# 64-wide attention: batch steps placed anew, the output in halves, and a quad's row sums from two additions that TensorE joins in PSUM

## Time and profile before

| | us |
|---|---|
| median of 3 runs (5639.06 to 5645.49) | 5644.86 |
| profiled execution | 5641.47 |
| its span | 5639.6 |
| TensorE busy (matmul) | 4575.4 (81%) |
| VectorE busy | 3741.0 (66%) |
| ScalarE busy | 3418.5 (61%) |
| GpSimd busy | 1389.8 (25%) |
| scores' exponentials of this stage, ScalarE, 512 | 545.5, idle before 159.0 |
| weighted values of this stage, TensorE | 486.0, idle before 62.3 |
| additions of row sums into `sums_wide`, VectorE, 256 | 312.7, idle before 15.0 |

### The profile page before, as it was taken

One profiled execution on the slowest core, in us unless ns is written; L12 is line 12 of the kernel. 1 busy time (PEld: TensorE's weight loads), 2 busy tenths in 40 slices (PEclk: granted clock), 3 DMA queues, 4 the chain that ended last, 5 costly groups with the idle time before them and its releaser, 6 DMA issues. The chain is left out here.

```text
span 5639.6 us, 96980 instructions
## 1 busy us (share of the span) xinstructions
PE 4575.4 (81%) x30964; PEld 2298.6 (41%) x31060; DVE 3741.0 (66%) x7483; ACT 3418.5 (61%) x5445; POOL 1389.8 (25%) x1406
## 2 busy tenths in 40 slices
PE   6999869478888967958888576788888888988758
PEld 2222359434444437922222254333333333333335
DVE  5443464477777766467777762777877887787671
ACT  5999755435555545548888523666665766666423
POOL 1101047423434406722333055000000000000037
PEclk9999979779999988979999788899999999999978
DMA  3222221313323313242222324000000000000123
GB/s 86 67 56 61 58 55 49 77 47 99 90 88 94 87 51 66 49 100 52 61 58 54 86 47 91 1 1 0 0 0 0 0 0 0 0 0 0 40 61 56
DMA packets 228306, 266.49 MB, mean 47 GB/s; under 512 B 36906, under 2 KB 194442, under 8 KB 221640
## 3 DMA queue, kind: packets, MB, share of 16 engines
q1 hardware_dynamic: 184468, 195.51, 13.0%
q0 software_dynamic: 43520, 66.97, 6.6%
HBM read 164.90 MB, written 96.65 MB: 46 GB/s over the span
## 5 line engine op out<-in xcount | busy, mean ns | idle before, releaser
L4022 ACT ACTIVATE prob_wide<-slot_wide,peak_wide 128x1024 f32<-128x1024 f32 x512 | 545.5, 1126 | 159.0 <-PE slot_wide L3894 159.0
L2184 ACT ACTIVATE prob_decay<-slot_decay 128x640 f32<-128x640 f32 x512 | 358.9, 706 | 342.9 <-PE slot_decay L2031 341.8
L3300 POOL DMA_INDIRECT xg_choice_b<-xn_rows_choice_b,ids_choice_b x64 | 61.3, 958 | 1952.0 <-DVE ids_choice_b L3570 1933.1
L2518 DVE TENSOR_TENSOR slot_decay<-slot_decay,dtab_decay 128x512 f32<-128x512 f32 (+3 forms) x1024 | 454.2, 494 | 128.0 <-PE slot_decay L2010 108.1
L3910 PE MATMUL obank_wide<-prob_wide,v_wide 128*64 128x512 f32 x2048 | 486.0, 618 | 62.3 <-DVE zT_wide L4182 44.5
L1000 ACT ACTIVATE prob_rms<-slot_rms 128x1024 f32<-128x1024 f32 x512 | 503.7, 1088 | 53.9 <-PE slot_rms L834 51.5
L1000 ACT ACTIVATE prob_relative<-slot_relative 128x1024 f32<-128x1024 f32 x512 | 497.6, 1046 | 40.2 <-PE slot_relative L834 38.6
L1373 DVE TENSOR_TENSOR prob_relative<-prob_relative,rtab_relative 128x1024 f32<-128x1024 f32 (+1 forms) x256 | 395.1, 1549 | 134.8 <-ACT prob_relative L1000 126.6
L3894 PE MATMUL slot_wide<-qT_wide,kT_wide 64*128 64x512 f16 x3072 | 387.5, 380 | 32.8 <-ACT prob_wide L4022 28.6
L4168 DVE TENSOR_TENSOR sums_wide<-sums_wide,prob_wide 128x1024 f32<-128x1024 f32 x256 | 312.7, 1222 | 15.0
L858 PE MATMUL obank_relative<-prob_relative,vaug_relative 128*32 128x512 f32 x2048 | 276.2, 612 | 39.8 <-DVE prob_relative L1373 38.2
(11 more groups left out here) (894 smaller groups left out, 10274.1 us busy)
## 6 DMA issues: line engine op xcount, KB each, us to landing
scratch_decay<-parts_decay SPq DMA_DIRECT2D x192, 128.0 KB, 2.4
qst_decay<-scratch_decay SPq DMA_DIRECT2D x128, 128.0 KB
scratch_rms<-parts_rms SPq DMA_DIRECT2D x96, 128.0 KB
kst_rms<-scratch_rms POOLq DMA_DIRECT2D x96, 128.0 KB, 5.5
kst_decay<-scratch_decay SPq DMA_DIRECT2D x192, 64.0 KB
kin_decay<-scratch_decay SPq DMA_DIRECT2D x192, 64.0 KB
scratch_relative<-parts_relative SPq DMA_DIRECT2D x96, 128.0 KB
kst_relative<-scratch_relative POOLq DMA_DIRECT2D x96, 128.0 KB, 6.2
```

What stands on the lines that cost most here:

```text
L2184: nc.scalar.activation(prob[:, Q % 2, j, 0:c1 - c0], slot[:, u % 3, c0:c1], ACT.Exp).then_inc(exp_done, 1)
L2518: last = nc.vector.tensor_tensor(sl, sl, dtab[:, h, 0:m], ALU.mult)
L4022: nc.scalar.activation(prob[:, Q % 2, u % 4, :], slot[:, u % 2, :], ACT.Exp, scale=peak[:, 1:2]).then_inc(exp_done, 1)
```

```diff
--- before.py
+++ after.py
@@ -3639,13 +3639,15 @@
         q_high, k_high = sem("q_high"), sem("k_high")
         x_high, w_high, w_low = sem("x_high"), sem("w_high"), sem("w_low")
         heads_turned, heads_scaled, v_scaled = sem("heads_turned"), sem("heads_scaled"), sem("v_scaled")
-        v_filled, v_low, v_high = sem("v_filled"), sem("v_low"), sem("v_high")
+        v_filled, v_kept = sem("v_filled"), sem("v_kept")
         s_filled, exp_done, r_done, z_ready = sem("s_filled"), sem("exp_done"), sem("r_done"), sem("z_ready")
         summed = sem("wide_summed")
         root_in, ln_done, root_out = sem("root_in"), sem("ln_done"), sem("root_out")
         x_first, x_second, x_rest = sem("x_first"), sem("x_second"), sem("x_rest")
         r_logged, r_guessed = sem("r_logged"), sem("r_guessed")
         y_filled, x_updated, dve_step = sem("y_filled"), sem("x_updated"), sem("dve_step")
+        spread_in, spread_ln, spread_out = sem("spread_in"), sem("spread_ln"), sem("spread_out")
+        x_biased = sem("x_biased")
 
 
         raw = prob[:].rearrange("p a b c -> p (a b c)")
@@ -3660,27 +3662,25 @@
                  (all_scales[0], rows(A[w["qs"]].rearrange("h o d -> (h o d)"))),
                  (all_scales[1], rows(A[w["ks"]].rearrange("h o d -> (h o d)")))]
 
-        HALVES_AT = {(1, "C"): (0, 0), (2, "A"): (0, 1), (2, "B"): (1, 0), (2, "C"): (1, 1), (3, "A"): (2, 0),
-                     (3, "B"): (2, 1), (3, "C"): (3, 0), (4, "A"): (3, 1)}
-        NORMS_AT = {(2, "C"): 0, (3, "A"): 1, (3, "C"): 2, (4, "B"): 3}
-        TURNS_AT = {(5, "B"): 0, (5, "C"): 1, (6, "A"): 2, (6, "B"): 3, (6, "C"): 4, (7, "A"): 5, (7, "B"): 6, (7, "C"): 7}
+        HALVES_AT = {(1, "A"): (0, 0), (1, "B"): (0, 1), (1, "C"): (1, 0), (2, "A"): (1, 1), (2, "C"): (2, 0),
+                     (3, "A"): (2, 1), (3, "B"): (3, 0), (3, "C"): (3, 1)}
+        NORMS_AT = {(1, "C"): 0, (2, "B"): 1, (3, "B"): 2, (4, "A"): 3}
+        TURNS_AT = {(4, "B"): 0, (4, "C"): 1, (5, "A"): 2, (5, "C"): 3, (6, "A"): 4, (6, "C"): 5, (7, "A"): 6, (7, "C"): 7}
+        VALUES_AT = {(0, "B"): (0, 1), (0, "C"): (2, 3)}
+        HALF = C // 2
 
         def bench_steps(Q, place, prev, nxt):
             if Q == 0 and place == "A" and not prev:
                 for c in range(FIRST_TURNS, C):
                     yield "TURN", c, 0
-            if Q == 0 and place == "B":
-                yield "V", 0
-            if Q == 0 and place == "C":
-                yield "V", 1
-                yield "V", 2
-            if Q == 1 and place == "A":
-                yield "V", 3
-            if Q == 1 and place == "B":
-                if nxt:
-                    yield "TURN_X",
-                if prev:
-                    yield "Y",
+            for t in VALUES_AT.get((Q, place), ()):
+                yield "V", t
+            if nxt and Q == 0 and place == "C":
+                yield "TURN_X",
+            if prev and Q == 1 and place == "B":
+                yield "Y", 1
+            if Q == 6 and place == "B":
+                yield "Y", 0
             if nxt and (Q, place) in HALVES_AT:
                 yield "QK", *HALVES_AT[Q, place]
             if nxt and (Q, place) in TURNS_AT:
@@ -3705,27 +3705,28 @@
                 yield from bench_steps(Q, "A", prev, nxt)
                 if nxt and Q == 0:
                     yield "LN_STATS",
-                yield "SUM", Q, 0
                 yield from norm_steps(Q, "A", nxt)
                 if pv:
                     yield "PV", (Q - 1) % C
                     yield "R", (Q - 1) % C
+                if nxt and Q == 0:
+                    yield "LN_ROOT",
+                    yield "LN_ROWS",
                 yield from bench_steps(Q, "B", prev, nxt)
                 yield "S", 4 * Q + 2
                 yield "S", 4 * Q + 3
                 if pv:
                     yield "Z", (Q - 1) % C
-                if nxt and Q == 0:
-                    yield "LN_ROWS",
+                yield "SUM", Q, 0
                 yield from norm_steps(Q, "B", nxt)
                 yield from bench_steps(Q, "C", prev, nxt)
                 yield "SUM", Q, 1
-                yield "SUM", Q, 2
                 yield from norm_steps(Q, "C", nxt)
 
         def first_part():
             yield "START",
             yield "LN_STATS",
+            yield "LN_ROOT",
             yield "LN_ROWS",
             yield "TURN_X",
             for t in range(TPB):
@@ -3826,6 +3827,8 @@
                             drained = FIRST_TURNS
                         user[0] = (q_turned, drained)
                         user[1] = (k_turned, drained)
+                        if at_start(b, NB):
+                            user[1] = (x_updated, 2 * NB - 1)
                     if step == "TURN_X":
                         pe.wait_ge(xn_ready, n + 1)
                         bench_free(0)
@@ -3868,7 +3871,7 @@
                                                         start=(k == 0), stop=(k == len(PRODUCTS) - 1),
                                                         skip_group_check=True)
                             last.then_inc(v_filled, 1)
-                            user[j] = ((v_low, v_high)[j], b * TPB + (t + 1))
+                            user[j] = (v_kept, b * (2 * TPB) + (2 * t + j + 1))
                     if step == "TURN":
                         c, later = a
                         m = n if later else b
@@ -3901,8 +3904,7 @@
                         c = b if Q < C - 1 else o
                         pe.wait_ge(exp_done, c * UNITS + 4 * (Q + 1))
                         if Q == 0:
-                            pe.wait_ge(v_low, (c + 1) * TPB)
-                            pe.wait_ge(v_high, (c + 1) * TPB)
+                            pe.wait_ge(v_kept, (c + 1) * (2 * TPB))
                         if not (at_start(c, 0) and Q == 0):
                             pe.wait_ge(z_ready, c * C + Q)
                         for kb in range(TPB):
@@ -3917,20 +3919,24 @@
                         pe.wait_ge(summed, c * C + (Q + 1))
                         if not (at_start(c, 0) and Q == 0):
                             pe.wait_ge(z_ready, c * C + Q)
-                        for hh in range(2):
-                            last = nc.tensor.matmul(rbank[W * hh:W * hh + W, :], ones[:],
-                                                    sums[:, Q % 2, hh * S:(hh + 1) * S],
-                                                    start=True, stop=True, skip_group_check=True)
+                        for pair in range(2):
+                            for hh in range(2):
+                                last = nc.tensor.matmul(rbank[W * hh:W * hh + W, :], ones[:],
+                                                        sums[:, pair, hh * S:(hh + 1) * S],
+                                                        start=(pair == 0), stop=(pair == 1), skip_group_check=True)
                         last.then_inc(r_done, 1)
                     if step == "Y":
-                        pe.wait_ge(z_ready, (o + 1) * C)
+                        part = a[0]
+                        m = o if part else b
+                        pe.wait_ge(z_ready, m * C + (part + 1) * HALF)
                         bench_free(1)
                         for t in range(TPB):
-                            for c in range(C):
+                            for c in range(part * HALF, (part + 1) * HALF):
                                 last = nc.tensor.matmul(bench[:, 1, t * D:(t + 1) * D], zT[:, c, t * P:(t + 1) * P],
-                                                        woT[:, c, :], start=(c == 0), stop=(c == C - 1))
+                                                        woT[:, c, :], start=(c == part * HALF),
+                                                        stop=(c == (part + 1) * HALF - 1))
                         last.then_inc(y_filled, 1)
-                        user[1] = (x_updated, o + 1)
+                        user[1] = (x_updated, m * 2 + (part + 1))
                 pe.wait_ge(first_loaded, 16 * len(first_loads))
                 pe.wait_ge(heads_turned, 1)
                 nc.tensor.transpose(rbank[0:2 * C, 0:P], largest[:, 2, 0:2 * C], ident[:]).then_inc(setup_pe, 1)
@@ -3979,6 +3985,14 @@
                         act.wait_ge(setup_dve, 2)
                         nc.scalar.activation(kw[:], obank[:, 0:C], ACT.Copy, scale=kinv[:, 0:1]).then_inc(setup_act, 1)
                         act.wait_ge(setup_act, 3)
+                    if step == "LN_ROOT":
+                        act.wait_ge(spread_in, n + 1)
+                        nc.scalar.activation(stats[:, :, 9], stats[:, :, 8], ACT.Ln).then_inc(spread_ln, 1)
+                        act.wait_ge(spread_ln, n + 1)
+                        nc.scalar.activation(stats[:, :, 9], stats[:, :, 9], ACT.Exp, scale=-0.5).then_inc(spread_out, 1)
+                        if at_start(b, -1):
+                            for m in range(4):
+                                keep_weights(m)
```

(66 more changed lines are left out.)

## The result

| | before | after |
|---|---|---|
| median, us | 5643.81 (4 runs) | 5698.42 (5697.95 to 5699.97, 4 runs) |
| ratio, 95% interval | | 1.0099 [1.0081, 1.0116] |
| profiled span, us | 5639.6 | 5696.1 |
| first scores of the stage to the start of its last exponential, us | 3563.8 to 5290.3 = 1726.5 | 3564.0 to 5349.0 = 1785.0 |

The account below looks back on a forecast made before the run. TensorE was taken to bound the 64-wide attention stage: 7.3 - 8.0 - 1.2 = -1.9 us a batch, -30 us over sixteen, plus a few us at the stage's start, gave 5612 us, range 5560 to 5680 in 8 of 10 cases.

Parts of the forecast that it names:

- The step that TensorE sets the pace: 64-wide attention stage: TensorE busy 755 of 860 us over eight batches, VectorE 678, so TensorE sets the pace.
- VectorE's lighter load is worth nothing by itself: Attention stage: additions, value copies and normalisation work leaving VectorE pay only through TensorE's waits, 10.3 us a batch together.
- The term for the matmuls: Row sums: two more 128x512 matmuls per quad add 117 to 133 us, some 7.3 us a batch, on TensorE.
- the two prices that it named: Matmul pair in the attention stage: 1.04 us from the row sums, 0.91 us from the weighted values.
- the size of the idle time that would go: TensorE in the attention stage: idle falls from 13.1 to near 5 us a batch, 8 us less.
- the three waits named: TensorE over eight batches: 34.2 us before values, 31.5 before weighted values, 16.6 before transposes, mostly for VectorE.
- what stays mostly ScalarE's: TensorE's remaining idle time, near 5 us a batch, is mostly due to ScalarE, which takes all value copies.
- The slow work: Weighted values slowed after waits: 1.8 us a batch of such work, 1.2 us of it expected back.
- The slower side of the forecast: Waits only move to ScalarE, half of 10.3 us stays, no slow work returns: +2.2 us a batch, 5680 us.

## Why the prediction was wrong

The forecast was some 30 us faster (5612 us, 5560 to 5680); the kernel became 55 us slower.

**The main cause is the second pair of row-sum matmuls that the change puts on TensorE.** With that pair alone left out of the changed kernel (half of the units then miss from the row sums, all else stays) it took 5605.3 us in place of 5698.4: 93 us less, more than the whole slowdown. The row sums' matmuls took 133.6 us before and 242.2 us after, 109 us more, so 85% of their time is seen in the kernel's. The whole trade (the pair added, a VectorE addition dropped, the first addition moved behind the division) gives the same picture: the changed kernel without it, with three additions in their old places and one pair of matmuls, took 5600.5 us, 98 us less than with it and 46 us less than the kernel before; the trade put alone into the kernel before cost 102 us. These differences are good to about 5 us, since the kernel before took 5643.8 to 5648.7 us in the three sets of runs.

**The step that TensorE sets the pace was right,** and so was the view that VectorE's lighter load is worth nothing by itself and pays only through TensorE's waits. What it pays depends on the order of VectorE's steps. With the first addition behind the division, as in the change, and one pair of matmuls, dropping the third addition took 71 us off (5675.9 to 5605.3 us), mostly by TensorE's wait before the row sums (56.7 to 6.4 us). But three additions with the first in its old place, ahead of the weighted values, took 5600.5 us: as little as two in the new order, with VectorE busy 1289 us in the stage and not 1135. Two pairs of matmuls with the first addition in its old place were not run, so how the 98 us divide between the trade and the move is not shown. The Trainium skill, "Perfetto Trace Analysis", section Identifying the Most-Contended Engine, calls the engine with the highest occupancy the most contended one and says to optimise it first, while TensorE's headroom is to be judged by other measures than its busy time. The runs agree with that order: the pair of matmuls that cost 93 us went onto the engine that was busy 1509 of 1727 us, the addition came off one that was busy 1345.

**The term for the matmuls was nearly right.** 7.3 us a batch were forecast, the lower end of the two prices that it named; (242.2 - 133.6)/16 = 6.8 us were measured.

**The step that failed is the size of the idle time that would go.** The forecast let TensorE's idle time fall from 13.1 us a batch to 5, by 8 us. Over the whole stage it fell from 217.6 to 173.3 us, 2.8 us a batch. These 5.2 us a batch are nearly the whole miss of 5.5 us (3.6 us slower a batch in the stage, where 1.9 us faster was forecast). Two of the three waits named did shrink: before the weighted values from 59.9 to 0 us, before the values from 63.5 to 23.8 us (and one not named, before the scores, from 32.8 to 16.0 us). But the third, before the transposes, grew from 37.8 to 106.8 us, where the forecast had it shrink by more spacing. Nor is what stays mostly ScalarE's, as forecast: 106.7 us before the transposes and 6.4 us before the row sums, of 173.3 us, end on VectorE. Two reasons lie in the new tables, and the forecast had both in the diff. The first transposes moved to place B of quad 4, behind the norm at place A that they need, with only one quad's weighted values and row sums between: 3.02 us of wait in each of two batches shown by the timeline, 45.2 us in the stage. Later ones stand at C and then A of the next quad, three times a batch where it was twice, with only the scores between them, while VectorE works off Z and an addition, newly placed behind Z, before it empties the bank: 61.5 us. With other places for the transposes alone the changed kernel took 30 us less. With the first addition moved back ahead of the weighted values, in the form with three additions, 75 us went (5675.9 to 5600.5 us): an addition behind Z, the division, holds both the query bank and the row sums up.

**The slow work came back in one place and went in another.** After some waits TensorE works for a while at a lower granted clock, as the rows below show. The forecast took 1.2 us a batch off for that, all in the weighted values; they did fall from 486.0 to 467.7 us, 1.1 us a batch. But scores rose from 387.5 to 395.8 us and transposes from 160.9 to 167.3 us, 0.9 us a batch: the waits now stand before the transposes, and the scores come right behind these. After one of the 3.02 us waits before the first transposes they and the scores behind them took 1.96 and 2.74 us (they took 1.09 and 1.47 us after another such wait):

```profile
...
4315.80 1.96 PE L3882 MATMUL bench_wide<-ident_wide,qk_wide 128*128 128x128 f32 x8 [3.02 <-DVE qk_wide L4165]
4317.69 2.74 PE L3897 MATMUL slot_wide<-qT_wide,kT_wide 64*128 64x512 f16 x12
...
```

Granted clock in two stretches of 5.5 us, the first after such a wait in one batch, the second after one in the next (PEclk is the third value from the end; 1.00 is 2.4 GHz and 0.50 is 1.2 GHz):

```profile
...
4203.50:4209.00 5.50, 4.91 (x40) 2.67 (x40) 3.80 (x6) 4.69 (x7) 0.00 (x0) 1.00 0.00 0
4315.70:4321.20 5.50, 5.40 (x24) 3.15 (x25) 3.31 (x5) 3.12 (x4) 0.00 (x0) 0.50 0.00 0
...
```

The output's matmuls, now in halves, took (124.5 - 118.8)/16 = 0.4 us a batch more, which the forecast left out. In all: +6.4 us of TensorE's work and -2.8 us of idle time a batch, where +7.3 - 1.2 and -8.0 were forecast. The slower side of the forecast, 5680 us, kept half of the named waits (5.1 of 10.3 us a batch) and no gain by the clock. Of these waits 8.2 us a batch stayed, (23.8 + 106.8)/16, and the clock gave back 1.1 - 0.9 = 0.2 us.

What stays open: why so much of the wait before the transposes that better spacing removes returns before the scores (24 of 46 us with the trade, 24 of 27 us without). The releaser there is ScalarE's exponential (37.4 of 40.1 us). Without the trade the spacing still gave 12 us, but as busy time at a higher granted clock (1514.2 to 1500.2 us at 0.96 and 0.98) and not as idle time. It was not tried whether fewer copies on ScalarE would change that. Nor was the share of each of the other parts (value copies, layer norm, output in halves) in their joint 46 us measured.

## What to carry to other kernels

Before moving work from one engine to another, read which of them sets the pace in that stage: here 109 us of matmuls went onto the engine that was busy 87% of the stage, and leaving them out gave 93 us back. What is taken off the engine beside it pays only where the other waits for it: a third addition on VectorE (busy 1296.5 us in place of 1134.9) cost 71 us with the first one behind the division, and the three took no more time than two once the first one stood early. When waits are to pay for added work, list each step's new neighbours in the order of the engine that it waits for; a wait removed at one step easily comes back at the next (here +69 us before the transposes against -116 us before weighted values, values and scores). Test an order with its parts apart: with the same three additions the kernel took 5675.9 or 5600.5 us, by the place of the first one alone.

## What the runs showed of the hardware

A GpSimd addition slowed one VectorE instruction. VectorE's second step of the division takes 692 ns as a rule and never over 693 ns in the kernel before, where GpSimd adds nothing in this stage, but up to 1406 ns in the changed kernel. In each of three successive batches (around 4146, 4258 and 4371 us) one of these instructions took 1.38 us, beside GpSimd's addition of the bias. VectorE and GpSimd around one such place (start, duration, engine, group):

```profile
...
4145.61 0.68 DVE L4195 TENSOR_TENSOR rfix_wide<-rbank_wide,rinv_wide 128x512 f32<-128x512 f32 x1
...
4145.89 1.26 POOL L4222 TENSOR_TENSOR X<-X,bo_t_wide 128x512 f32 x1 [111.70 <-DVE xn_wide L198]
4146.32 1.38 DVE L4196 SCALAR_TENSOR_TENSOR rfix_wide<-rfix_wide,rinv_wide 128x512 f32<-128x512 f32 x1
...
```

GpSimd's addition runs from 4145.89 to 4147.15 us. VectorE's step that reads PSUM and one tile of SBUF overlaps its start and takes 0.68 us as always; the next one, with both inputs in SBUF, starts at 4146.32 and ends at 4147.70, 0.55 us after GpSimd is done. The Trainium skill, "SBUF — State Buffer", section SBUF: two separate sides, states that a VectorE operation with two SBUF inputs and a GpSimd operation that reads SBUF need the same port pair, which one of them holds for its whole instruction while the other waits. The trace agrees, to 0.14 us: starting when GpSimd is done, the one with two SBUF inputs would have ended at 4147.84 us and ended at 4147.70, 0.69 us longer than usual, and the other took no longer. It is 97.5 - 87.9 = 9.6 us on VectorE over the stage, and no run here shows that it touched the time.
